# The last twelve attention steps in pairs over five banks, the last maxima placed by VectorE

## The diff under test

The ring of banks for the exponentials' scores gets two more banks, those of the second-last maxima, for the last twelve steps (52 to 63). TensorE fills two steps (four banks) and then does the products of the two steps before. The loop's tail with its places for the sums is replaced by `tail_pair`. `probs` has four buffers instead of three. For the last unit the split and the eight copies are VectorE's. VectorE divides the first sums before it quantises the FFN weights, and the second in the middle of that. The turning of the FFN weights leaves the ring and goes behind the projection of the last unit, into bank 2.

```diff
-PROBS = 3
-OUT_A, OUT_B = 66, 71
+PROBS = 4
+TAIL = STEPS - 12
...
+RING_END = (R0, R0 + 1)
...
-SIDE = {..., 54: ("turned_query", 0),
-        73: ("w_turn", 0)}
+SIDE = {..., 54: ("turned_query", 0)}
...
+RING_TAIL = len(OPENING_SIDE) + 2 * TAIL + len(SIDE)
...
-        b = RING_START[n] if n < start else RING[(n - start) % len(RING)]
+        if n < start:
+            b = RING_START[n]
+        elif n < RING_TAIL:
+            b = RING[(n - start) % len(RING)]
+        else:
+            turn = (RING_TAIL - start) % len(RING)
+            b = (RING_END + RING[turn:] + RING[:turn])[(n - RING_TAIL) % (len(RING_END) + len(RING))]
...
+                def tail_pair(j):
+
+                    if j % 8 == 0:
+                        pe.wait_ge(max_set, 8 * (j // 8 + 1))
+                    for step in (j, j + 1):
+                        banks = [next_bank(), next_bank()]
+                        for half in range(2):
+                            for g in range(2):
+                                exp_fill(step, g, half, banks[g])
+                    product_v(j - 2)
+                    product_v(j - 1)
+
+                def turn_weights():
+                    pe.wait_ge(wq_ready, 1)
+                    pe.transpose(bank(W_BANK)[:, 0:P], wf_sb[:], ident).then_inc(w_turned, 1)
...
-                    if j == STEPS - 1:
-                        project_out()
...
-                for i in range(LAST):
+                for i in range(STEPS):
...
-                    if i == OUT_A:
+                pe.wait_ge(r_used, STEPS - 1)
+                for j in range(TAIL, STEPS, 2):
+                    tail_pair(j)
+                    if j == TAIL:
                         sum_pairs(0)
-                    if i == OUT_B:
+                    if j == TAIL + 6:
                         sum_pairs(1)
+                    if j == STEPS - 2:
+                        project_out()
                 product_v(STEPS - 2)
                 product_v(STEPS - 1)
                 project_last()
+                turn_weights()
...
-                pe.wait_ge(ring_read, slots_before("w_turn", 0))
+                pe.wait_ge(wfT_ready, 1)
...
                 evacuate(NP - 1)
+                act.wait_ge(w_turned, 1)
+                act.copy(wfT[:], bank(W_BANK)[:, 0:P]).then_inc(wfT_ready, 1)
...
+                def split_last():
+                    ...
+                    dve.tensor_tensor(mparts[:, :, :, 0], neg, none, ALU.add).then_inc(m_split, 1)
+                    dve.wait_ge(m_split, 4 * LAST_UNIT + 1)
+                    dve.tensor_tensor(rest, neg, mparts[:, :, :, 0], ALU.subtract).then_inc(m_split, 1)
+                    dve.wait_ge(m_split, 4 * LAST_UNIT + 2)
+                    dve.tensor_tensor(mparts[:, :, :, 1], rest, none, ALU.add).then_inc(m_split, 1)
+                    dve.wait_ge(m_split, 4 * LAST_UNIT + 3)
+                    dve.tensor_tensor(mparts[:, :, :, 2], rest, mparts[:, :, :, 1], ALU.subtract).then_inc(m_split, 1)
+
+                def place_last():
+                    dve.wait_ge(m_turned, NP)
+                    for k in range(P // QUAD):
+                        for g in range(2):
+                            dst = QS[max_rows(g), LAST_UNIT, :].rearrange("p (t q) -> p t q", t=QT)[:, :, quad(k)]
+                            dve.tensor_copy(dst, mrows[k * QUAD:k * QUAD + NPART, :, g, :]).then_inc(max_set, 1)
...
-                turn_max(NP - 1)
+                split_last()
+                turn_max(LAST_UNIT)
+                place_last()
+                divide(0)
                 dve.wait_ge(wf_loaded, 16)
                 for k in range(QUANT_STEPS):
+                    if k == QUANT_STEPS // 2:
+                        divide(1)
                     quantise_step(k, wf_sb[:], wt_buf[:], we_buf[:], wr_buf[:], wd_buf[:], wf_sb[:], NB, wq_ready)
                 dve.wait_ge(wq_ready, 1)
-                divide(0)
-                divide(1)
...
-                for unit in range(NP):
+                for unit in range(LAST_UNIT):
                     split_max(unit)
                     place_max(unit)
...
-                pool.wait_ge(max_set, 8 * NP)
+                pool.wait_ge(bias_added, 1)
                 pool.memset(oT[last_rows, 1, :], 0.0).then_inc(consts_set, 1)
```

More of the change, by code:

```diff
@@ L53 @@
 TURNING = NP - 1
+LAST_UNIT = NP - 1
 STORED = NP - QUICK - 1
@@ L116 @@
                 ("value", 0), ("keys", (1, 2)), ("keys", (1, 3)), ("value", 1), ("second", 0), ("value", 2))
-SIDE = {18: ("value", 3), 21: ("turn", ROT), 23: ("turn", TURN), 27: ("turn", LATENT), 54: ("turned_query", 0),
-        73: ("w_turn", 0)}
+SIDE = {18: ("value", 3), 21: ("turn", ROT), 23: ("turn", TURN), 27: ("turn", LATENT), 54: ("turned_query", 0)}
 def max_at(t):
@@ L215, in build @@
         negr = sb("negr", [P, 2 * QT])
+        rest_last = sb("rest_last", [P, 2 * QT])
         zeros = sb("zeros", [P, 2 * QT])
@@ L269, in build @@
         y_ready, y_stored = sem("y_ready"), sem("y_stored")
+        w_turned, wfT_ready = sem("w_turned"), sem("wfT_ready")
         def bank(i):
@@ L309, in build @@
         LAST_BANK = (0, 1)
+        W_BANK = R0
         def sums_units(job):
@@ L504, in side @@
                     else:
-                        pe.wait_ge(wq_ready, 1)
-                        mm = pe.transpose(bank(b)[:, 0:P], wf_sb[:], ident)
+                        raise ValueError(kind)
                     mm.then_inc(ring_full, 1)
@@ L684, in exps_and_fills @@
                         product_v(j - 2)
-                    if j == STEPS - 1:
-                        project_out()
-                for i in range(LAST):
-                    if i < STEPS:
-                        max_wait(i)
+                for i in range(STEPS):
+                    max_wait(i)
                     if i < FIRST_E:
@@ L694, in _ @@
                     for n, j in enumerate(exps_at(i)):
-                        exps_and_fills(j, i if i < STEPS and n == 0 else None)
+                        exps_and_fills(j, i if n == 0 else None)
                     if i in SIDE:
                         side(*SIDE[i])
-                    if i == OUT_A:
+                pe.wait_ge(r_used, STEPS - 1)
+                for j in range(TAIL, STEPS, 2):
+                    tail_pair(j)
+                    if j == TAIL:
                         sum_pairs(0)
-                    if i == OUT_B:
+                    if j == TAIL + 6:
                         sum_pairs(1)
+                    if j == STEPS - 2:
+                        project_out()
                 product_v(STEPS - 2)
@@ L758, in side @@
                     else:
-                        ins = act.copy(wfT[:], bank(b)[:, 0:P])
+                        raise ValueError(kind)
                     ins.then_inc(ring_read, 1)
@@ L867, in turn_max @@
                                   mparts[:].rearrange("p t g c -> p (t g c)")).then_inc(m_turned, 1)
+                def split_last():
+                    neg = negm[:, LAST_UNIT % 2, :].rearrange("p (t g) -> p t g", t=QT)
+                    none, rest = [ap[:].rearrange("p (t g) -> p t g", t=QT) for ap in (zeros, rest_last)]
+                    dve.wait_ge(neg_ready, NP)
+                    dve.wait_ge(m_turned, LAST_UNIT)
+                    dve.tensor_tensor(mparts[:, :, :, 0], neg, none, ALU.add).then_inc(m_split, 1)
[11 more added lines that the diff above has]
+                            dve.tensor_copy(dst, mrows[k * QUAD:k * QUAD + NPART, :, g, :]).then_inc(max_set, 1)
                 def divide(job):
```

## The computation

```python
# x: (1, 2048, 128) float32, 16 heads of 8 dimensions
query = heads(ct_q @ Wu_q_w + Wu_q_b) + heads(rope(ct_q @ Wq_r_w + Wq_r_b))   # ct_q = x @ Wd_q_w + Wd_q_b
key   = heads(ct_kv @ Wu_k_w + Wu_k_b) + heads(rope(x @ Wk_r_w + Wk_r_b))     # ct_kv = x @ Wd_kv_w + Wd_kv_b
value = heads(ct_kv @ Wu_v_w + Wu_v_b)
attn  = softmax(query @ key.T / sqrt(144))
x1 = layernorm(x + merge(attn @ value) @ Wo_w + Wo_b)
# FFN: x1 and the weight are rounded in blocks of 32 to an FP6 grid with a scale each
out = layernorm(x1 + quantise(x1) @ quantise(weight).T + bias)
```

## The kernel as it stood

| | |
|---|---|
| median of 3 runs | 135.83 us (135.80 to 136.48) |
| span of the profiled execution, slowest core | 135.3 us |
| spans of the eight cores | 132.6 to 135.3 us |
| mean granted TensorE clock by core | 0.984 to 0.992 |
| TensorE busy | 119.3 us (88%) |
| VectorE busy | 103.7 us (77%) |
| ScalarE busy | 89.6 us (66%) |
| GpSimd busy | 37.3 us (28%) |
| chain that ended last | PE 50%, DVE 26%, ACT 10%, issue 6%, POOL 5% |

### One profiled run, no edit

How to read it: one execution, slowest core, us unless ns; L and a number is a source line. 1 busy time by engine, 2 the same in 40 slices (tenths; PEclk the granted TensorE clock), 3 DMA queues, 4 the chain that set the end, 5 groups by cost and what they waited for, 6 DMA issues and landing times.

```text
span 135.3 us, 3114 instructions; the slowest of 8 cores (132.6 to 135.3 us)
## 1 busy us (share of the span) xinstructions
PE 119.3 (88%) x1162; PEld 49.7 (37%) x1162; DVE 103.7 (77%) x189; ACT 89.6 (66%) x174; POOL 37.3 (28%) x121
## 2 busy tenths in 40 slices
PE   7999996999789967996998999999999889899830
PEld 2364432547453313331332333333333232454420
DVE  3037777899999774796899989998995956169963
ACT  4034876552578895897899999899999788500010
POOL 7200000005360061387844304304505611002000
PEclk9999999999999999999999999999999999999996
DMA  4893333204899960000002300000000000000001
GB/s 116 116 324 86 112 107 111 73 18 99 189 136 137 103 148 29 0 2 5 0 12 51 108 8 5 0 0 5 2 0 5 0 0 5 0 0 0 2 0 39
DMA packets 4244, 7.28 MB, mean 54 GB/s; under 512 B 722, under 2 KB 2914, under 8 KB 4134
## 3 DMA queue, kind: packets, MB, share of 16 engines
q1 hardware_dynamic: 4230, 7.09, 24.7%
HBM read 5.65 MB, written 1.43 MB: 52 GB/s over the span
## 4 chain that ended last, share of the span: by engine, by line
PE 50%; DVE 26%; ACT 10%; issue 6%; POOL 5%; DVEq 0%; POOLq 0%
DVE pmax L852 15%; PE ps L592 12%; PE ps L575 8%; PE ps L544 7%; ACT probs L768 6%; PE ps L393 5%; PE ps L437 4%; PE ps L489 3%; PE ps L409 2%; PE ps L496 2%; POOL QS L1076 2%; ACT k_bf L733 1%; DVE nt L966 1%; DVE mrows L866 1%; PE ps L417 1%
## 5 line engine op out<-in xcount | busy, mean ns | idle before, releaser
L852 DVE TENSOR_REDUCE pmax<-ps 128x2 f32<-128x1024 f32 x64 | 74.8, 1213 | 9.8 <-PE ps L544 9.7
L768 ACT ACTIVATE probs<-ps 128x512 f32<-128x512 f32 x128 | 68.1, 605 | 7.6 <-PE ps L575 7.2
L592 PE MATMUL ps<-probs,VS 128*9 128x256 f32 x512 | 39.5, 381 | 3.6 <-ACT probs L768 1.8
L575 PE MATMUL ps<-QS,KS 51*128 51x256 bf16 x256 | 36.0, 272 | 2.3 <-DVE pmax L852 1.6
L544 PE MATMUL ps<-KS,QS 51*128 51x512 bf16 x128 | 34.0, 383 | 1.1 <-ACT KS L737 0.6
L575 PEld LDWEIGHTS ps<-QS,KS 51*128 51x128 bf16 x256 | 14.0, 94 | 30.4 <-DVE pmax L852 13.3
L1062 POOL TENSOR_TENSOR mparts<-negm,zeros 128x4 bf16<-128x4 f32 x8 | 1.7, 212 | 56.0 <-DVE negm L859 56.0
L1076 POOL COPY QS<-mrows 3x64 bf16<-3x64 bf16 x64 | 14.8, 232 | 7.0 <-DVE mrows L866 3.7
L393 PE MATMUL ps<-warm 128*128 128x512 bf16 x53 | 14.7, 442 | 1.0 <-DVE warm L820 1.0
L592 PEld LDWEIGHTS ps<-probs,VS 128*9 128x9 f32 x512 | 7.9, 88 | 17.2 <-ACT probs L768 10.6
L544 PEld LDWEIGHTS ps<-KS,QS 51*128 51x128 bf16 x128 | 9.9, 93 | 9.8 <-ACT KS L737 3.6
(11 more groups left out here) (126 smaller groups left out, 93.5 us busy)
## 6 DMA issues: line engine op xcount, KB each, us to landing
k_parts<-k_bf SPq DMA_DIRECT2D x8, 120.0 KB
late_sb<-w_late SPq DMA_DIRECT2D x1, 579.5 KB, 11.6
KS<-k_parts SPq DMA_DIRECT2D x6, 96.0 KB
KS<-k_parts SPq DMA_DIRECT2D x2, 288.0 KB
x_sb<-xT SPq DMA_DIRECT2D x2, 256.0 KB, 6.5
x_sb<-xT SPq DMA_DIRECT2D x1, 512.0 KB, 8.1
tab_sb<-tables SPq DMA_DIRECT2D x1, 512.0 KB, 13.4
KS<-k_parts SPq DMA_DIRECT2D x2, 192.0 KB
```

What stands on the lines that cost most here:

```text
L575: mm = pe.matmul(bank(b)[:, half * SQ:(half + 1) * SQ], KS[rows, unit, kb * P:(kb + 1) * P], QS[rows, unit, :], start=True, stop=True)
L592: mm = pe.matmul(ps[tile * QUAD:tile * QUAD + VW, PVB, 0:SQ], VS[:, 2 * pairs + half, 2 * unit + g, :], probs[:, j % PROBS, g, half * SQ:( ...
L768: act.activation(probs[:, j % PROBS, g, :], bank(b), ACT.Exp, scale=INV_TEMP).then_inc(ring_read, 1)
L852: dve.tensor_reduce(pmax[:, unit % 2, 2 * qt:2 * qt + 2, kc], ps[:, b:b + 2, :], AX.X, ALU.max).then_inc(r_used, 1)
```

## Timing with the edit

The edit saved 1.6% of the run time.

The changed kernel takes 133.92 us (133.88 to 134.32, 4 runs) where the kernel before took 135.81 us beside it; the ratio is 0.984, 95% interval 0.980 to 0.987. The forecast was 133.8 us.

What follows compares the result with a forecast made beforehand. ScalarE and TensorE share the limit behind the last maximum: TensorE's 14.6 us from 100.7, with 0.7 us of mutual waits, ends near 116.0 instead of 118.1. Taking 2.0 us off 135.83 gives 133.8 us, between 132.9 and 135.2.

Steps and rivals of the forecast that it cites:

- The last maxima would stand at 104.2 to 105 us: Last unit's maxima, split, turned and copied on VectorE: in place at about 104.2 to 105 us; first scores using them started at 106.30.
- TensorE would begin steps 52 and 53: With two more banks, TensorE can start steps 52 and 53 once the second-last maximum is read, about 100.7 us.
- TensorE's work is 14.6 us: TensorE from 100.7: 12 x 0.33 fills, 14 x 0.55 products, sums about 1.0 and 0.86, projection 1.09; gives 115.3 us.
- The two engines would wait for each other: TensorE and ScalarE wait at product 56 (the evacuation) and behind the second sum, about 0.7 us together.
- ScalarE's work ends 13.1 us behind `negm`: ScalarE from 100.5 us: 13 steps of 1.05 us and two evacuations of 0.4, giving 115.0 us.
- ScalarE always has four banks to go through: In the last steps ScalarE always has four banks to go through, so sums and projections no longer starve it.
- The weights' turn goes where TensorE only fills: The weights' turn goes where TensorE otherwise only fills; VectorE's work ends about a microsecond before it is wanted.
- The rival: Four fills before products cause ScalarE waits, second division holds projection: half a microsecond in each of five pairs, 136.3 us; slower 0.05.

## Review

### Why the prediction was right

The main cause of the gain is that TensorE gets through the last twelve steps of attention (52 to 63) in 14.84 us instead of 16.98, from the first fill of step 52 to the end of the last product: it changes less often between groups of matmuls and waits less for ScalarE. Two more banks for the exponentials' scores, and filling two steps at a time over them, give about 1.5 us of that; the earlier placing of the last maxima and the moved turn of the FFN weights give the rest. From the start of the last negated maximum (`negm`) to the last evacuation, below "the stage", the kernel took 16.19 us before and 14.04 us after on all eight cores, 2.15 us less. These parts are differences between kernels that were run:

- VectorE placing the last maxima and the turn of the FFN weights behind the last products: 0.66 us together (16.19 to 15.53). The kernel with 15.53 goes in single steps over three banks and also has the new order of the divisions, the fourth `probs` buffer, and the first sums one step earlier. Placing and turn alone on the kernel before gave 0.32 and 0.33 us, so, if the parts simply add, nothing measurable is left for the other three.
- two more banks for the exponentials' scores, with single steps: 0.83 us (15.53 to 14.70; the two kernels also differ in the order of the four fills of a step and their waits, which cost 1.39 us on three banks and was not tried on five).
- two steps at a time: 0.66 us (14.70 to 14.04). Whether pairs also need the fourth `probs` buffer was not tried.

The whole stretch of TensorE, before and then after (windows; us, then busy time and count of PE, PEld, DVE, ACT and POOL, granted clock, DMA):

```profile
101.10:118.08 16.98, 16.08 (x201) 5.99 (x197) 9.89 (x22) 13.47 (x27) 5.01 (x16) 1.00 0.01 2
99.96:114.80 14.84, 13.60 (x200) 6.13 (x196) 12.10 (x34) 12.84 (x26) 1.22 (x2) 1.00 0.01 2
```

TensorE's visible idle time did not fall: 0.90 us before, 1.24 us after. What fell is the time of its groups, which hold the matmuls and also short waits between the matmuls of a group (four fills took up to 0.73 us before, against 0.39 undisturbed). By the prices of groups in the two chains (0.33 us for four fills, 0.54 for eight; 0.55 for eight products, 0.98 for sixteen; 0.86 a set of sums, 1.09 the projection, 0.26 the turn of the weights) the work is 14.7 us before and 13.3 after, an estimate, which leaves 2.3 and 1.5 us of waits. So about 1.4 us of the gain is work, 0.3 of it the turn and the rest fewer changes between groups, and 0.8 us is waits. This split does not add change by change: single steps over five banks have more changes between groups, and yet took 6.68 us from the start of the second sums to the last evacuation, where the changed kernel took 6.69.

Pairs need the banks. Pairs over three banks made the stage 18.46 us (20.0 on two cores) and the kernel 139.38 us, 2.7% slower than before. And what placing gives depends on both: taken back from the changed kernel it costs 0.66 us, added to the kernel before it gives 0.32 us, since there TensorE comes to the steps that use the last maxima only 3.9 us behind `negm`, by its own work, where GpSimd's copies were done after 4.3 us.

Step by step:

*The last maxima would stand at 104.2 to 105 us instead of 106.3, from a split of 0.8 us, a transpose of 0.3 and copies of 0.8 to 1.6 us.* Right. The split took 0.80 us, the transpose 0.31, the copies 1.59 us; together 2.97 us from the start of the reduction instead of 4.34, which is 104.9 us on the clock of the trace before. The copies came out at the top of the range: each of 3x64 bf16 values took 0.17 us and the next began 0.2 us after its start, the same as for the 128x4 operations. They were in time by only 0.12 us. The Trainium skill, VectorE: DVE Perf Modes, section "The TRN2 errata — SBUF-src ops pay a fixed extra latency per instruction", says that VectorE operations that read SBUF are slowed by a fixed cost per instruction, so that many small ones pay it each time. The trace agrees: a 3x64 copy and a 128x4 addition both took 0.17 us.

*TensorE would begin steps 52 and 53 1.2 us ahead of the last `negm`.* It began them 0.82 us ahead, at 99.96 us against `negm` at 100.78, behind the products of step 49. That is no gain for step 52, which began 0.81 us ahead of `negm` in the kernel before too; what is new is that step 53 follows at once, where before it began 0.12 us behind `negm`.

*TensorE's work is 14.6 us.* Too much: the pieces come to 3.6 us of fills, 6.9 of products, 1.7 of sums and 1.1 of projection, 13.3 us. The forecast took the prices of small groups (0.33 us for four fills, 0.55 for eight products), but a group twice as long took less than twice the time: eight fills 0.54 us and sixteen products 0.98 us.

*The two engines would wait for each other for 0.7 us.* Too little: from the first fill of step 52 at 99.96 us to the end of the last product at 114.80 are 14.84 us, so 1.5 us of it are waits. The forecast had counted two, for the evacuation of unit 6 and behind the second sums. The first took 0.36 us. Of the waits at the second half of a pair, for ScalarE to read the third bank of the pair ahead, there are three (0.29, 0.26 and 0.29 us); only the last stands behind the second sums. The rest comes in because four fills that stand alone in front of a wait take 0.39 us and not 0.33.

*ScalarE's work ends 13.1 us behind `negm`, close to TensorE's.* Its last exponential ended 12.84 us behind `negm` (113.62 less 100.78). The sum had two evacuations of 0.4 us in it where only one comes ahead of the last exponential, and no waits, where ScalarE waited 0.82 us.

The two errors of TensorE's sum are of opposite sign, 1.3 us too much work and 0.8 us too little waiting, and a third, the later start, is 0.4 us; the end came 14.04 us behind `negm`, against 14.1 us in the forecast (116.0 less 101.9). That the sum came out within 0.1 us is luck: the sizes offset each other. The direction and the main parts of the mechanism were right, but for one step.

*ScalarE always has four banks to go through, so that the sums and the projection no longer starve it.* This step failed. ScalarE still ran dry behind both sums, for 0.32 and 0.50 us. From 99 us on it waited 1.0 us in three waits after and 2.1 us in five before. The waits (engine line waited for: us, times, longest) of the kernel before from 99 to 118 us, first line, and of the kernel after from 99 to 115 us:

```profile
ACT probs L768 <- PE ps L575: 2.1, 5, 0.8
...
PEld ps L587 <- ACT probs L799: 3.3, 7, 0.5
...
ACT probs L799 <- PE ps L587: 1.0, 3, 0.5
PE ps L587 <- ACT probs L799: 0.8, 3, 0.3
```

Behind the fills of a pair four banks stand filled, but TensorE then does two steps' products and the sums before it fills again. When the sums begin, ScalarE has 1.0 to 1.1 us of filled banks left; the sums take 0.98 us and the next bank is ready 0.48 us behind them, 1.46 us in all. The timeline shows it at the second sums:

```profile
108.13 1.05 PE L617 MATMUL ps<-outT,late_sb 128*32 128x256 f32 x12
109.11 0.61 PE L587 MATMUL ps<-QS,KS 51*128 51x256 bf16 x8
109.59 4.03 ACT L799 ACTIVATE probs<-ps 128x512 f32<-128x512 f32 x8 [0.50 <-PE ps L587]
```

What this cost was not measured by itself, and it need not be little: behind each of the two dry times the chain of waits goes on in ScalarE's exponentials, from 102.83 and from 109.59 us, and comes back to TensorE only at 107.27 and 111.31. Only at the very end is TensorE alone late: ScalarE ended its last exponential at 113.62 us, 0.15 us before TensorE came to the products of the last two steps, as the projection stood ahead of them.

*The weights' turn goes where TensorE only fills, and VectorE is free a microsecond before it is wanted.* Right. VectorE ended quantising at 113.90 us and the additions behind it at 114.42, and then waited 1.57 us for the last projection. With the turn moved alone on the kernel before, the stage was 0.33 us shorter; the time of that kernel, 135.96 us, does not show it.

*The rival: four fills ahead of the products put the products behind ScalarE, and the second division in the midst of the quantising holds the projection, 136.3 us.* Half of its mechanism exists: on three banks the wait ahead of the products was 0.83 us at each pair, and the kernel 3.5 us slower than before; on five banks it is 0.3 us at three of six pairs, and pairs are still 0.66 us faster than single steps. The second half doesn't: with both divisions behind the quantising the stage was only 0.12 us longer.

From the stage to the time: 2.15 us less in the stage and 1.89 us less in the median, against 2.0 us in the forecast (its own ends, 118.1 and 116.0 us, differ by 2.1). The start of the stage differs between cores by up to 2.7 us, and the slowest core decides, so a difference of 0.3 us between the two can come from that spread; it was not traced further.

### What to carry to other kernels

When two engines pass banks to each other near balance, count how many banks stand filled at the moment the producer turns to something else, and compare it with the length of that something; banks and batch size go together, and the same batching over too few banks turned a gain of 1.6% into a loss of 2.7% (a part of it from TensorE's clock, below). Where a stage is identical on all cores and what leads up to it isn't, measure the stage: it settled parts of 0.3 us that the time of the slowest core could not show. And an experiment that undoes one part must keep the order of waits of the old code too: one that waited for two banks at once was off by 1.39 us.

### What the runs showed of the hardware

With pairs over three banks the granted clock of TensorE fell to half on cores 3 and 4 inside the stage. On core 3 it was 1.00 up to 114 us, in stretches in which TensorE worked 1.18, 1.17 and 1.25 of 2 us (106 to 108, 108 to 110 and 112 to 114), and 0.95 in the next 1.5 us, in which it worked 0.66 us; then it was 0.50 (windows; us, then busy time and count of PE, PEld, DVE, ACT and POOL, granted clock, DMA):

```profile
112.00:114.00 2.00, 1.25 (x20) 0.48 (x20) 1.97 (x3) 1.86 (x4) 0.06 (x1) 1.00 0.00 0
114.00:115.50 1.50, 0.66 (x12) 0.26 (x8) 1.36 (x5) 1.26 (x3) 0.55 (x1) 0.95 0.05 11
115.50:118.00 2.50, 2.50 (x22) 0.82 (x18) 0.76 (x3) 1.22 (x3) 0.00 (x0) 0.50 0.00 0
118.00:119.00 1.00, 1.00 (x7) 1.00 (x7) 0.02 (x1) 0.00 (x0) 0.00 (x0) 0.61 0.00 0
119.00:121.00 2.00, 1.51 (x20) 0.68 (x20) 0.57 (x2) 0.37 (x1) 0.00 (x0) 1.00 0.00 0
```

A granted 0.50 is the lower of the two levels, 1.2 GHz. Sixteen products took 1.90 us at it instead of 1.05, and the stage on these two cores was 20.0 us instead of 18.46. The other six, with the same program and the same waits, kept 18.46 us. In the kernels before and after the clock was 1.00 through the whole stage. So these two cores lost 1.55 us to the clock, on top of the waits. The fall came right behind the sixth of the waits of 0.82 to 0.84 us; that the waits brought it about, and why only on two of eight cores, is not shown.
